# Sums of the values in one piece of both key halves at every fourth step of an attention stage

## The edit

Each of the four calls of `values` per eight steps is issued behind another step. Before, the two halves `a` of group 0 stand behind steps 7 and 9 and those of group 1 behind steps 10 and 12 (and so on every eight steps); after, both halves of group 0 stand behind step 8 and both of group 1 behind step 12. The products and their data are the same.

```
-                for g, a, after in ((0, 0, 7), (0, 1, 9), (1, 0, 10), (1, 1, 12)):
+                for g, a, after in ((0, 0, 8), (0, 1, 8), (1, 0, 12), (1, 1, 12)):
                     U, off = divmod(i - after, 8)
                     if off == 0 and 0 <= U < FOURS // 2:
                         values(2 * U + g, a)
```

## The computation

```
x = x + tanh(g_xattn[0]) * L0_xattn(layernorm(x), ctx, ctx, gamma)

def L0_xattn(q, k, v, gamma):          # 8 heads, dq = dv = 8
    qk  = einsum('bhdq,bhdl->bhql', qh, kh) / sqrt(8)
    sm  = softmax(qk, axis=-1)
    ret = einsum('bhql,bhdl->bhdq', sm, vh)
    return gamma * ret
```

## Where the time went without the edit

| What | Value |
| --- | --- |
| Median of three runs | 1574.7 us (1573.37 to 1575.56) |
| The profiled execution | 1574.85 us, span 1573.1 us |
| Granted TensorE clock, mean | 0.891 |
| PE busy | 1277.3 us (81%) |
| VectorE busy | 1032.4 us (66%) |
| ScalarE busy | 699.6 us (44%) |
| GpSimd busy | 630.9 us (40%) |
| Maxima, line 597 | 256 reductions, 1216 ns each |
| Exponentials, line 546 | 512, 602 ns each |
| Values, line 658 | 2048 records, 204.3 us, mean 479 ns |
| Scores, lines 629 and 634 | 1024 records each, 201.2 and 199.9 us |

### Its profile

How to read it: one execution, slowest core, us unless ns; L and a number is a source line. 1 busy time by engine, 2 the same in 40 slices (tenths; PEclk the granted TensorE clock), 3 DMA queues, 4 the chain that set the end, 5 groups by cost and what they waited for, 6 DMA issues and landing times. The chain is left out here.

```text
span 1573.1 us, 24534 instructions
## 1 busy us (share of the span) xinstructions
PE 1277.3 (81%) x8860; PEld 596.2 (38%) x8932; DVE 1032.4 (66%) x1914; ACT 699.6 (44%) x1166; POOL 630.9 (40%) x902
## 2 busy tenths in 40 slices
PE   2678787787888443797997998997998998998988
PEld 0222222222222222343543543543543543543535
DVE  6766676666675266659759758758758758758433
ACT  1466666666667503461361461461461451451121
POOL 5354545455452312254254254254253253253141
PEclk9977777878789766799999998999999998998999
DMA  6768887666763300000000000000000000000000
GB/s 182 173 157 218 227 201 183 165 161 165 168 158 84 109 13 14 1 14 1 14 14 1 14 15 0 14 14 1 15 14 1 15 14 1 14 14 0 14 1 14
DMA packets 106683, 102.15 MB, mean 65 GB/s; under 512 B 18370, under 2 KB 93635, under 8 KB 106307
## 3 DMA queue, kind: packets, MB, share of 16 engines
q1 hardware_dynamic: 105266, 94.02, 23.9%
q10 hardware_dynamic: 1296, 6.55, 1.4%
HBM read 60.70 MB, written 38.80 MB: 63 GB/s over the span
## 5 line engine op out<-in xcount | busy, mean ns | idle before, releaser
L597 DVE TENSOR_REDUCE neg_max<-s 128x4 f32<-128x1024 f32 x256 | 304.4, 1216 | 135.4 <-PE s L634 134.7
L546 ACT ACTIVATE probs<-s 128x512 f32<-128x512 f32 x512 | 280.3, 602 | 153.7 <-PE s L629 151.1
L1306 PE MATMUL X<-a_masked,area 128*128 128x512 bf16 x1334 | 304.5, 379 | 6.9 <-DVE gated L1042 6.4
L634 PE MATMUL s<-area 48*128 48x256 bf16 x1024 | 199.9, 327 | 37.5 <-DMA area<-parts_scratch 28.4
L629 PE MATMUL s<-area 50*128 50x256 bf16 x1024 | 201.2, 316 | 21.6 <-DVE neg_max L597 13.6
L658 PE MATMUL pv<-probs,area 128*32 128x256 f32 x2048 | 204.3, 479 | 0.3 <-ACT probs L546 0.3
L1042 DVE TENSOR_TENSOR gated<-sil,X 128x512 f32<-128x512 f32 x112 | 76.9, 686 | 175.9 <-ACT sil L922 175.4
L1306 PEld LDWEIGHTS X<-a_masked,area 128*128 128x128 bf16 x1344 | 129.7, 98 | 160.2 <-DVE gated L1042 9.8
L1306 PE MATMUL X<-xT_hi,area 128*128 128x512 bf16 x533 | 162.8, 381 | 24.7 <-DVE gated L1042 23.2
L922 ACT ACTIVATE sil<-X 128x512 f32<-128x512 f32 x112 | 66.9, 597 | 251.7 <-PE X L1306 251.7
L629 PEld LDWEIGHTS s<-area 50*128 50x128 bf16 x1024 | 78.1, 104 | 183.6 <-issue 72.5
(11 more groups left out here) (188 smaller groups left out, 2079.9 us busy)
## 6 DMA issues: line engine op xcount, KB each, us to landing
area<-parts_scratch SPq DMA_DIRECT2D x64, 384.0 KB, 6.2
parts_scratch<-parts SPq DMA_DIRECT2D x64, 192.0 KB, 2.3
parts_scratch<-parts SPq DMA_DIRECT2D x96, 128.0 KB, 2.2
pv_scratch<-pv_sb SPq DMA_DIRECT2D x64, 128.0 KB
area<-in_values_dram SPq DMA_DIRECT2D x32, 128.0 KB, 2.6
area<-pv_scratch SPq DMA_DIRECT2D x32, 128.0 KB
area<-inverse_scratch SPq DMA_DIRECT2D x32, 128.0 KB
h<-summaries SPq DMA_DIRECT2D x32, 128.0 KB
```

Of the source, the lines that this page charges most:

```text
L546: nc.scalar.activation(probs[:, i % PROBS, :, :].rearrange("p a q -> p (a q)"), s2[:, place_of_head[i] % 3, :], ACT.Exp, scale=SCALE).then ...
L597: nc.vector.tensor_reduce(neg_max[:, T % 2, :, h, :], s1[:, 2 * (n % 2):2 * (n % 2) + 2, :].rearrange("p b (m l) -> p b m l", m=2), AX.X, ...
L634: last = nc.tensor.matmul(s1[:, 2 * (n % 2) + b1, k * D:(k + 1) * D], first[rows1, 0, k * P:(k + 1) * P], first[rows1, 1, :], start=True, ...
L1306: last = mm(out, lhs[a], rhs[b], start=start and i == k == 0, stop=stop and 3 * i + k == n - 1, skip_group_check=True)
```

## Measured

The kernel now needs 0.78% more time.

The kernel takes 1585.98 us (median of 4 runs, 1584.80 to 1589.52) against 1574.09 us before (also four runs): a ratio of 1.0078, 95% interval 1.0059 to 1.0097, or 12 us more. The profiled execution took 1586.85 us (span 1585.1 us).

A forecast was written before the change was run, and what follows sets the result against it. It took the attention tile loop through TensorE, VectorE, GpSimd and the next turn as the bound, no engine alone. About 0.25 us more per tile over 32 tiles gave +8 us: 1582 us, range 1569 to 1597.

The forecast's parts named there:

- The idle time behind step 15: Attention tile loop, ahead of step 16: with the piece after step 15 gone, TensorE idles about 1.0 us for ScalarE's copy.
- The price of a joint: Attention tile loop, low clock: a joined second piece costs 0.85 us against about 1.13 per piece, gaining near 0.3 per joint.
- 0.25 us more per tile: Attention tile loop: step 21 comes 0.6 us later at the low clock, partly hidden by VectorE; 0.25 us average, 32 tiles.
- The counting of pieces: Steps 16 to 21, low clock: four pieces with two joints, 4.0 us, instead of three, 3.4 us: 0.6 us later.

## Afterwards

### Why the prediction was right in its number and wrong in its cause

In what follows a piece is one call of `values` (the products of four heads for one half of the keys), a joined piece is two such calls in a row, and the turn of the maxima is the transpose of line 642, once per tile.

**The main cause of the slowdown.** In the last 34 steps of the attention stage, behind the last turn of the maxima, the granted clock falls to 0.50 (1.2 GHz) and stays there for 30 us; before, it was 1.00 (2.4 GHz) to the end. With the new order in these steps alone the kernel took 1585.9 us against 1574.1, the whole loss; with the old order in these steps alone put back, 1577.1 us. The mean clocks show it for every execution and not only for the profiled ones: 0.890 to 0.895 in the four of the new kernel, against 0.897 to 0.903 in the ten with the old order put back in the end; and 0.881 to 0.886 in the five with the new order in the end alone, against 0.890 to 0.896 in the 26 of the kernel before beside them. In the profiles, from the last turn of the maxima to the first work of the next stage:

| Kernel | Last turn, us | To the next stage, us | Rest, us |
| --- | --- | --- | --- |
| before | 502.6 | 34.4 | 1036.1 |
| after | 502.9 | 45.8 | 1036.4 |
| old order in the end | 502.4 | 34.1 | 1039.0 |
| new order in the end only | 503.7 | 45.1 | 1039.8 |
| after, one joined piece a step earlier | 499.6 | 34.7 | 1037.0 |
| before, one piece a step later | 505.7 | 35.2 | 1039.4 |
| after, pieces apart from step 487 on | 503.6 | 36.9 | 1039.1 |
| joined behind steps 7 and 12 throughout | 542.5 | 33.6 | 1038.3 |

**Why it falls.** Two things meet. Step 480 has to wait 0.92 us for ScalarE's copy of the last turned maxima, as the piece that stood in that wait now stands behind it; and joined pieces make the order uneven, so that TensorE also waits for exponentials. With the joined piece moved one step earlier into that wait, and all else new, the clock stayed up (1575.5 us), as it did with all pieces joined behind steps 7 and 12; with the wait opened but the pieces apart it stayed up too in the profiled execution (1578.5 us). In all three kernels that have both, it fell. Why just the two together suffice isn't settled: only one profile of each was read, the mean clocks of the kernel with the wait alone (0.885 to 0.892) leave room for a short fall in some executions, and in the kernel with the new end alone the fall came some 3 us later than in the kernel after, around the next wait for an exponential (0.47 us).

**Why it stays down.** At the low clock each four steps and a joined piece take 3.7 us, 0.26 us of it waiting for an exponential, and this repeats to the end. With pieces apart from step 487 on, the clock was back about a microsecond after the first of them, no wait having come since 508.9 us, and the end took 36.9 us instead of 45.8. So the joined pieces are needed for it to last; that it is their waits, and not the order itself, is argued. The Trainium skill, "TensorE: Matmul & The Clock Gate", section "A second HAM failure mode: psum-queue depth-cycling", tells of a kernel in which short idle times between groups of matmuls make the clock swing between its two levels. The traces here agree in that waits of under 1 us (0.92, then 0.26 us) go with the low clock, and differ in that the clock doesn't swing back for 30 us.

**The idle time behind step 15: right.** The prediction saw that the piece behind step 15 filled TensorE's wait for ScalarE's copy of the maxima, and foresaw about 1.0 us of idle time there with the piece gone; it measured 1.15 us per tile.

**The price of a joint: right.** A second piece joined to the first was put at 0.85 us at the low clock; it measured 0.86, against 1.14 for one behind a step of its own (304.20 to 305.76 us before, less a step of 0.42), so 0.3 us is saved. At the full clock the second costs 0.44: a joined piece took 1.01 us to the next step and a single one 0.57.

**0.25 us more per tile: wrong.** This was the whole sum of +8 us, and the loop of the profiled execution was 0.8 us longer in all 31 periods (464.8 us from the first turn to the last, before 464.0). In all seven traces that bear on it the loop took 461.0 to 465.2 us in the four kernels with the new loop and 464.0 to 467.1 us in the three with the old one. The failed step is that most of steps 14 to 22 run at the low clock in either order, the clock taken as given; that it might rise sooner stood only among the reasons why the forecast might fail. With the new order it was 0.83 over the loop instead of 0.80. Added up over stretches of 1 us from 38 to 503 us, it was low for 154 us instead of 188: before, 26 of the 27 low stretches lasted 6.8 us, and after, 12 of 27 lasted half of that. This too holds in every execution: with the new loop and the full clock at the end, the mean was 0.897 to 0.905 in twenty executions, against 0.890 to 0.896 before. TensorE's busy time from 40 to 500 us fell from 361.5 to 334.3 us, about 0.9 us per tile, by the clock and the joined pieces together. That is about what the new idle time took, 1.15 us less the 0.1 us that it was before. Around one turn it took 6.93 us from the turn to step 21, and 6.95 us before. No run separates the terms. The prediction also put a tile at 15.7 us; from the first turn to the last it is 464.0 / 31 = 15.0 us.

**The end of the stage: missing.** The prediction looked only at the steady loop. That the time (1586 against 1582 us, range 1569 to 1597) came out near the forecast is luck of size: 8 us foreseen where about 1 us arose, and nothing foreseen where 11 to 12 us arose.

**The counting of pieces has limits.** Applied to pieces joined behind steps 7 and 12, it gave 0.5 to 0.7 us less per tile. The kernel took 1612.6 us, 1.3 us more per tile: the counting left out the third joined piece, behind step 23, which holds back VectorE ahead of the statistics, and that only two pairs of scores ahead have a place, so that TensorE waited 23.4 us for the maxima (6.3 us before, 160 to 440 us). The clock over the loop was 0.73 instead of 0.80. What each of these costs isn't shown.

**Still open.** The stages behind attention took 1036.1 to 1039.8 us in code that no experiment changed, and each figure is from one execution. So the 3 us by which the old order in the end alone stays above before can't be given to the new loop.

### What to carry to other kernels

Look at the last periods of a software pipeline by themselves: an order that costs nothing in the steady loop can meet TensorE with half its work there, and a clock lost there is paid on every step that is left. Before moving work away from a place, see which wait it was filling. Joining small products saves little (0.3 us here at the low clock) beside what an uneven order costs in waits of the engines that feed on it.

### What the runs showed of the hardware

- In these traces the same repeated order kept the full clock or kept the low one, by where it started. With joined pieces at the full clock TensorE waited 0.47 us in every 2.4 us and the clock stayed at 1.00; once low, it waited 0.26 us in every 3.7 us and the clock stayed at 0.50 for 30 us.
- One piece in 128, moved by one step into a wait of 0.92 us, took the kernel from 1586.0 to 1575.5 us.
- In the tile loop the new order, with about 1.0 us more of idle time per tile, had the low clock for less time than the old one: 154 us against 188, of 465.
